# A layer norm's roots on VectorE instead of ScalarE, and another place in the queue for stored weights

**Profile.** The page is one execution under the profiler, slowest core; times in us unless marked ns, Lnnn a source line. Parts: engine busy times, 40 slices in busy tenths (PEclk is TensorE's granted clock), DMA queues, the critical chain, the costliest instruction groups (busy, mean ns, idle before and its releaser), DMA issues.

```text
span 2147.1 us, 42589 instructions
## 1 busy us (share of the span) xinstructions
PE 2071.9 (96%) x14032; PEld 1890.3 (88%) x14032; DVE 1794.9 (84%) x4646; ACT 1715.6 (80%) x3911; POOL 1652.7 (77%) x1845
## 2 busy tenths in 40 slices
PE   5999999999999999999999999999999999999998
PEld 4888888888999899998998999989989899988887
DVE  5889899888988888888888988888888888886643
ACT  2888888888888888888888888888888888894332
POOL 2878888788888888887888888888888888872332
PEclk8999999999999999999999999999999999999999
DMA  5433233233422222223322222224222222221000
GB/s 164 121 91 96 88 101 91 56 106 92 126 77 78 77 80 79 79 59 92 108 72 79 82 77 77 82 72 131 63 72 79 68 77 82 50 62 50 21 20 30
DMA packets 76825, 172.13 MB, mean 80 GB/s; under 512 B 11456, under 2 KB 28224, under 8 KB 72512
## 3 DMA queue, kind: packets, MB, share of 16 engines
q1 hardware_dynamic: 76608, 169.43, 27.3%
HBM read 78.16 MB, written 24.12 MB: 48 GB/s over the span
## 4 chain that ended last, share of the span: by engine, by line
PE 74%; DVE 8%; POOL 6%; ACT 5%; DMA 4%; issue 3%; SPq 0%; DVEq 0%; ACTq 0%; POOLq 0%
PE sc L580 27%; PE zp L580 20%; PE mb L580 12%; PE tp L642 9%; PE tp L580 3%; DMA swp<-raw 3%; POOL swp L1380 2%; POOL e_sb L1392 2%; PE zp L658 2%; DVE e_sb L1162 1%; ACT sg L863 1%; POOL qk L1385 1%; DVE acc L1185 1%; DVE raw L1133 1%; DVE wt L1020 1%
## 5 line engine op out<-in xcount | busy, mean ns | idle before, releaser
L1392 POOL TENSOR_TENSOR e_sb<-e_sb,sg 128x128 f32<-128x128 f32 (+7 forms) x512 | 684.9, 1338 | 149.9 <-ACT e_sb L869 149.9
L580 PE MATMUL sc<-qk 128*128 128x256 f32 (+2 forms) x2304 | 543.0, 362 | 12.5 <-POOL qk L1385 6.7
L580 PEld LDWEIGHTS sc<-qk 128*128 128x128 f32 x2304 | 375.0, 191 | 54.1 <-DVE neg_max L1168 8.7
L869 ACT ACTIVATE e_sb<-e_sb,neg_max 128x128 f32<-128x128 f32 (+7 forms) x512 | 398.3, 778 | 25.3 <-DVE neg_max L1168 25.1
L580 PE MATMUL zp<-wt,v_sb 128*128 128x256 f32 x3072 | 410.4, 283 | 7.6 <-DVE acc L1185 7.3
L580 PEld LDWEIGHTS zp<-wt,v_sb 128*128 128x128 f32 x3072 | 392.9, 191 | 22.2 <-issue 12.3
L1162 DVE CUSTOM_DVE_ANT_0 e_sb<-sc,sg 128x128 f32<-128x128 f32 (+7 forms) x512 | 383.6, 749 | 24.0 <-POOL sg L1373 22.3
L580 PE MATMUL mb<-xt,wqkv 128*128 128x512 f32 x1512 | 399.5, 400 | 1.7 <-DVE part L1135 1.1
L1020 DVE TENSOR_TENSOR wt<-tp,wt 128x128 fp32r<-128x128 f32 (+2 forms) x768 | 364.2, 502 | 15.3 <-ACT wt L840 15.0
L840 ACT ACTIVATE wt<-tp 128x128 fp32r<-128x128 f32 (+2 forms) x768 | 334.8, 455 | 52.0 <-PE tp L642 51.9
L1380 POOL TENSOR_TENSOR swp<-swp,part 128x512 f32<-128x512 f32 x256 | 335.2, 1309 | 45.1 <-DVE part L1135 26.4
(11 more groups left out here) (95 smaller groups left out, 2861.4 us busy)
## 6 DMA issues: line engine op xcount, KB each, us to landing
swp<-raw SPq DMA_DIRECT2D x512, 128.0 KB, 2.3
wqkv<-wqkv_kept SPq DMA_DIRECT2D x24, 1536.0 KB, 6.9
wqkv_kept<-wqkv SPq DMA_DIRECT2D x8, 1536.0 KB, 5.1
wo<-wo_kept SPq DMA_DIRECT2D x24, 512.0 KB, 3.3
w_stage<-w_attn SPq DMA_DIRECT2D x32, 256.0 KB, 3.1
bias_sb<-biases SPq DMA_DIRECT2D x32, 130.0 KB, 2.3
xn<-x SPq DMA_DIRECT2D x4, 1024.0 KB, 6.3
wo_kept<-wo SPq DMA_DIRECT2D x8, 512.0 KB, 6.5
```

Source lines behind the costliest of these rows:

```text
L580: last = nc.tensor.matmul(dst, stat[a], mov[c], start=start and n == 0, stop=stop and n == 2, skip_group_check=not check)
L869: nc.scalar.activation(e, e, ACT.Exp, bias=neg_max[:, tile % TILES:tile % TILES + 1]).then_inc(exp_ready, 1)
L1392: nc.gpsimd.tensor_tensor(e, e, sg_tile(tile), ALU.mult).then_inc(w_ready, 1)
```

**Timings so far.**

| | before |
|---|---|
| median of 3 runs | 2155.51 us |
| lowest, highest | 2151.37, 2156.35 us |
| the profiled execution's own time | 2149.38 us |
| its span | 2147.1 us |
| mean granted TensorE clock | 0.994 |
| PE busy | 2071.9 us (96%) |
| DVE busy | 1794.9 us (84%) |
| ACT busy | 1715.6 us (80%) |
| POOL busy | 1652.7 us (77%) |

**Computes.**

```python
def _layernorm(x, axis=-1, eps=1e-05):
    m = jnp.mean(x, axis=axis, keepdims=True)
    v = jnp.var(x, axis=axis, keepdims=True)
    return (x - m) / jnp.sqrt(v + eps)
...
scores = jnp.einsum('bqhd,bkhd->bhqk', q, k) / ATTN_SCALE
scores = jnp.where(causal[None, None], scores, jnp.zeros((), dtype=scores.dtype))
max_v = jnp.max(jnp.abs(scores), axis=-1, keepdims=True)
sgn = jnp.sign(scores)
attn_w = sgn * jnp.exp(sgn * scores - max_v)
attn = attn_w / (jnp.sum(jnp.abs(attn_w), axis=-1, keepdims=True) + 1e-06)
z = jnp.einsum('bkhd,bhqk->bqhd', v, attn)
out = jnp.einsum('bqhd,hdm->bqm', z, W_O) + b_O
...
x = x + _L0_attn_ref(_layernorm(x, axis=-1), ...)
x = x + _L0_ffn_ref(_layernorm(x, axis=-1), ...)
```

**Change tried.**

1. In the shares within attention the eight variances get epsilon in one operation (into the other half of `rstd`) in place of two. ScalarE's square roots and VectorE's two reciprocals go. In their place VectorE works out one over the root of all eight: an integer guess from the bits of the number, and three Newton steps of three operations each, one of the ten operations in each of ten slots running (`root_share`). The last of them signals `ln_rstd` for both halves. The roots ahead of batch 0 and in the feed-forward part stay on ScalarE.
2. The stores of kept weights of batch 0 are issued behind the half swap of slot 6 of an eight (slots 22 and 6 of an iteration, and slot 36 for the last pair), in place of just ahead of that of slot 5 (slots 20 and 36). The bytes are the same.

```diff
--- before.py
+++ after.py
@@ -103,7 +103,9 @@
 TURN_VP = {27: 0, 30: 1, 31: 2, 33: 3}
 LAST_SCALE = {27: (0, 1), 29: (2, 3)}
 NORM_SLOT = 2
-NORM_ROOT = 5 * TILES + 4
+NORM_ROOT = 5 * TILES + 3
+ROOT_STEPS = 3
+ROOT_GUESS = float(0x5F3759DF)
 
 
 EARLY_GU = {SLOTS - 2: 0, SLOTS - 1: 1, SLOTS: 2}
@@ -195,6 +197,7 @@
         stats = sb("stats", [P, 4 * HALVES, 6])
         mv = sb("mv", [P, 4 * HALVES, 2])
         rstd = sb("rstd", [P, 2, 4 * HALVES])
+        root_part = sb("root_part", [P, 2 * 4])
         xn = sb("xn", [P, TILES, DM])
 
 
@@ -249,6 +252,7 @@
         ln_var = sem("ln_var")
         ln_std = sem("ln_std")
         ln_rstd = sem("ln_rstd")
+        root_step = sem("root_step")
         xn_ready = sem("xn_ready")
         lt_ready = sem("lt_ready")
         lt_hi = sem("lt_hi")
@@ -481,10 +485,13 @@
                         take_waits(sp)
                         fetch_wo(m, k % 2)
 
-                ws = w_split_at(s - 1)
-                if ws and ws[1] == W_CHUNKS - 1 and not fetch:
-                    k = ws[0]
-                    keep_weights(it * ITER_WS + W_CHUNKS * (k + 3), g * 2 + k + 2, k % 2)
+                if not fetch and g is not None:
+                    if s == FIRST_SLOT + 1 and g > 0:
+                        keep_weights(it * ITER_WS + W_CHUNKS * 2, g * 2 + 1, 1)
+                    if s == FIRST_SLOT + 1 + 2 * TILES:
+                        keep_weights(it * ITER_WS + W_CHUNKS * 3, g * 2 + 2, 0)
+                    if s == LAST_SLOT and g == ITERS - 2:
+                        keep_weights(it * ITER_WS + W_CHUNKS * 4, g * 2 + 3, 1)
 
             def turn(b):
                 it = b * ITERS + ITERS - 1
@@ -914,10 +921,6 @@
                 norms = LAST_NORM if last else TURN_NORM
                 if turn is not None and s in norms:
                     norm_high(turn, (norms[s],), (norm_bank(norms[s], last),) * 2)
-                b = it // ITERS
-                if SLOTS * (it % ITERS) + s == NORM_ROOT + (TILES if b == BATCH - 1 else 0):
-                    for half in range(2):
-                        norm_root(2 * b + 2 + half, half)
                 ws = w_split_at(s) if split else None
                 if ws:
                     k, chunk = ws
@@ -1047,7 +1050,7 @@
 
             def norm_recip(n, col):
                 at = slice(4 * col, 4 * col + 4)
-                dve.wait_ge(ln_std, n + 1)
+                dve.wait_ge(ln_std, n + 1 if n < 2 else n + 1 - 2 * BATCH)
                 nc.vector.reciprocal(rstd[:, 0, at], rstd[:, 1, at]).then_inc(ln_rstd, 1)
 
             def norm_apply(n, col, i, tile, to):
@@ -1060,6 +1063,30 @@
                 for i, (tile, to) in enumerate(zip(tiles, outs)):
                     last = norm_apply(n, col, i, tile, to)
                 last.then_inc(xn_ready, 1)
+
+            def root_share(t, b):
+
+                k = t - NORM_ROOT - (TILES if b == BATCH - 1 else 0)
+                if not 0 <= k <= 3 * ROOT_STEPS:
+                    return
+                n, done = 2 * (b + 1), b * (3 * ROOT_STEPS + 1) + k
+                var, y, y_bits, y_part = rstd[:, 1, 0:8], rstd[:, 0, 0:8], rstd[:, 0, 0:8].bitcast(I32), root_part[:, :]
+                if k == 0:
+                    dve.wait_ge(ln_var, n + 2)
+                    nc.vector.tensor_scalar(y_bits, rstd[:, 1, 0:8].bitcast(I32), -0.5, ROOT_GUESS, ALU.mult, ALU.add)\
+                        .then_inc(root_step, 1)
+                    return
+                dve.wait_ge(root_step, done)
+                if k % 3 == 1:
+                    nc.vector.tensor_tensor(y_part, y, y, ALU.mult).then_inc(root_step, 1)
+                elif k % 3 == 2:
+                    nc.vector.scalar_tensor_tensor(y_part, y_part, -0.5, var, ALU.mult, ALU.mult).then_inc(root_step, 1)
+                else:
+                    nc.vector.scalar_tensor_tensor(y, y_part, 1.5, y, ALU.add, ALU.mult).then_inc(root_step, 1)
+                    if k == 3 * ROOT_STEPS:
+                        dve.wait_ge(root_step, done + 1)
+                        take_waits(dve)
+                        dve.sem_inc(ln_rstd, 2)
 
             def norm_share(t, b):
 
@@ -1087,11 +1114,8 @@
                     for j in (2 * step - 4, 2 * step - 3):
                         norm_aggr(n + j // 4, j // 4, j % 4)
                 if step == 5:
-                    for half in range(2):
-                        norm_var(n + half, half)
-                if step == 6:
-                    for half in range(2):
-                        norm_recip(n + half, half)
+                    dve.wait_ge(ln_aggr, n * 4 + 8)
+                    nc.vector.tensor_scalar(rstd[:, 1, 0:8], mv[:, 0:8, 1], EPS_LN, None, ALU.add).then_inc(ln_var, 2)
                 if 7 <= step <= (10 if final else 14):
                     j = step - 7
                     done = norm_apply(n + j // 4, j // 4, j % 4, xn[:, j, :], xs[:, j, :] if final else xn[:, j, :])
@@ -1240,6 +1264,7 @@
                 if turn is not None and s - 1 in norms:
                     norm_low(turn, (norms[s - 1],), (norm_bank(norms[s - 1], last),) * 2)
                 norm_share(SLOTS * (it % ITERS) + s, it // ITERS)
+                root_share(SLOTS * (it % ITERS) + s, it // ITERS)
                 if last and s in LAST_SCALE:
                     dve.wait_ge(lt_ready, turn * (2 * KD) + KD)
                     take_waits(dve)
```

**Outcome.** New time over old: 0.995, so faster.

The changed kernel takes 2143.52 us (median of 5 runs, 2141.22 to 2147.44), the kernel before 2155.51 us (2151.37 to 2156.35); the ratio is 0.995 with a 95% interval of 0.9936 to 0.9963. Timed a second time it took 2144.37 us against 2152.3 us: 0.9959, 0.9945 to 0.9972. It is 9 to 11 us faster by these ratios.

A forecast was written before the change was run, and what follows sets the result against it. The prediction took TensorE to be the limit in attention. It summed 7.8 + 3 + 1 - 0.5 = 11.3 us, kept 10.5, and forecast 2145 us, 2139 to 2151 in 8 cases of 10.

The forecast's parts named there:

- The roots leave TensorE without work: Around the four roots in attention, ScalarE's table loads leave TensorE idle by way of GpSimd: 7.8 us to win.
- The clock term: At two of the four roots TensorE's granted clock is 0.91: another 3.6 us, of which 3 counted.
- VectorE's extra operations: Up to six more VectorE operations of about 0.17 us in each batch, spread over ten slots: 0.5 us back.
- The kept weights: Batch 0's stores of kept weights, moved behind the swap of slot 6, have two slots without a swap: 1 us won.
- The other side: GpSimd and ScalarE take the slack, waiting VectorE steps delay score work: nothing won, 2156 us; within 0.3% given 0.22.

**Why the time came out as forecast, and its parts did not.**

The forecast was 2145 us, 10.5 us less than before; measured were 2143.52 us, a ratio of 0.995 (0.9936 to 0.9963). The main cause, though, is not the one forecast. The stores of kept weights win about 6 us: with their new place alone the kernel took 2147.06 us against 2152.2 us (0.9971, 0.9959 to 0.9984). With the roots moved to VectorE and the stores left in place it took 2150.47 us (0.9994, 0.9984 to 1.0004), which is 1.3 us and not clear of zero. Two terms were mis-sized in opposite directions and mostly cancelled; that the total came out is luck.

**The roots leave TensorE without work: 7.8 us, and 3 us of clock. Right.** With the eight square roots in attention replaced by copies in the same places, so that only eight table loads of 1.28 us disappear, the kernel took 2140.62 us against 2152.2 us: 10.3 us, for 10.8 forecast. TensorE was then busy 20.00 us of 20 at three of the four roots. The clock term was right to be counted: in the two traces with ScalarE's roots in attention (the kernel before, and the one with the stores alone moved), TensorE stood still 1.66 to 1.68 us in one piece at each of the eight roots, and at five of them 3.4 us at 1.2 in place of 2.4 GHz followed (granted clock 0.91 in the window of 20 us). In three other kernels there was no dip at any of the twelve places: with copies for the roots, with the Newton operations left out, and with the slot of VectorE's longest step left free (it is told of below). So the same gap may bring a dip or not, and a dip is worth about 1.7 us when it comes; what decides it isn't settled here. The Trainium skill, page ScalarE: Activation LUTs, section What ACT_TABLE_LOAD costs, gives 1283 ns for the load and another 1380 ns of drain for every switch. This case's trace agrees with the first (1.28 us) and shows no second: load, roots and load fill 215.03 to 217.92 us without a gap, and the exponential starts at 217.94.

**VectorE's extra operations: 0.5 us back. Wrong, and the step that failed.** It took six more operations in each batch at about 0.17 us each; they are seven (one for epsilon and ten for the root, in place of four), but the price of one is what was wrong. The three kinds of Newton operation took 16.3 us in 36 (means 0.57, 0.41 and 0.38 us), because some did not finish until a product of GpSimd had ended: the longest took 2.08 us for eight columns, and all 13 that took over 0.3 us ended 0.02 to 0.03 us behind the end of a GpSimd operation. VectorE was busy 18.7 us longer in the whole kernel. With the nine Newton operations of each batch left out of the changed kernel, the four stretches of slots around the roots were 10.7 us shorter than in the kernel before; with them, 2.9 us shorter. So the price was 7.7 us by the traces, and 9 us by the timed runs of copies against steps (10.3 us won with the copies, 1.3 with the steps). By times, the changed kernel without those operations took 2138.09 us (0.994, 0.9925 to 0.9954), only 2 to 4 us below the change by ratio (5 to 6 by medians); how much of the 7.7 us reaches the end in a typical run is therefore less certain than that it is many times 0.5. The Trainium skill has a row that bears on this: GPSIMD Engine Reference, section Specifications, says that GpSimd's ways into SBUF are shared with VectorE, with contention for operations with two SBUF inputs or in a 2-port mode. The trace agrees as far as it goes: the held Newton operations have two inputs in SBUF, and beside GpSimd's products a low part with an input in PSUM keeps its usual time (`zt`, 0.41 to 0.43 us in all 256 cases of the kernel after, 132 of them while one GpSimd operation ran throughout). A `tensor_scalar` with one input in SBUF was held as well (1.29 us at its longest); no trace shows in which mode it ran. No run here separates the inputs' places by experiment.

**The largest part of that price was one operation in one slot.** In batch 0 VectorE also splits weight chunks, and one Newton operation stood between such a split and the accumulation that TensorE's bank waits for. It was held 2.08 us, TensorE waited 3.0 us (1.0 us without Newton operations), and its clock then dipped; the slot was 2.05 us longer than before and the next one 0.9 us. With this slot left free of a step in batch 0, and the rest of its chain one slot later, the kernel took 2139.65 us, beside 2144.37 us for the change on the same chip. Of these 4.7 us, 3.2 lie in batch 0's root stretch; the rest lies where nothing was edited and may be chance. The forecast had reasoned from the average: "spread over ten slots in which it is busy 18 of 20 us". The time was lost in the one slot where it was not spread.

**The kept weights: 1 us. Wrong, by a factor of six.** The forecast had looked at a number nearer to the size, GpSimd's 12.1 us of waits for swaps in batch 0, but sized the term by TensorE's idle time in the 15 us behind each store (0.1 to 1.4 us). But the stall reaches TensorE later. The 2.44 us that GpSimd waited at 133.96 us passed to ScalarE's copies (1.35 us) and VectorE's low part (2.00 us), and only then to TensorE (0.58 us at 137.41 us, 0.66 at 141.78). The stretch of ten slots behind that store fell from 39.5 to 37.3 us, and TensorE's idle time in it from 3.4 to 2.0 us. The difference lies in two slots of the kernel before, from 133.5 to 139.4 us (1.05 us) and from there to 145.8 us (1.35 us), less 0.26 in the next; the 15 us behind the store, issued at 124.7 us, end before the second.

**The other side.** The forecast's case for the other side was that the kernel would stay at 2156 us if a chain of waiting VectorE steps delayed the score work. VectorE's steps did delay it, though by being held beside GpSimd's work and not by waiting for one another. With the stores left in place they ate nearly all that the roots won (9 of 10.3 us); the stores made up for it.

What stays open: the traces also differ by up to 3.6 us in stretches that no edit touches (slots 98 to 166, 200 to 296, 330 to 418 and 458 to 511), some of it with a dip of the clock near 1905 or 1940 us. The parts, 1.3 and 6.2 us, add up to 7.5 us. The whole change won 10.8 us in one comparison (8.0 to 13.8) and 8.8 in the other (6.0 to 11.8), so the sum lies just outside the first interval and inside the second, and the parts are uncertain by over 2 us each themselves. Whether the two halves help each other beyond their sum isn't settled.

**What to carry to other kernels.**

A small operation costs its own length only if nothing holds it. Before work goes to VectorE, look for the GpSimd operations that run beside it and for what stands right behind it in the same slot, and keep it out of the slot in which another engine waits for what stands behind it. Price a transfer that delays another by the waits of the engine that uses it, and follow the stall until it reaches the bounding engine, some slots later. When a forecast is met, time the parts alone: here an error of about 8 us and one of 5 us hid each other.

**What the runs showed of the hardware.**

- A VectorE operation over 128x8 numbers in SBUF takes 0.15 us, or up to 2.08 us when a GpSimd product over 128x1024 is under way; it ended 0.02 us behind that product, and did the same in three traces (2.082, 2.081 and 2.079 us). In the kernel after, all 13 of 36 such steps that took over 0.3 us ended 0.02 to 0.03 us behind a GpSimd operation. The split of a weight chunk right ahead of it, with both inputs in SBUF, took 1.43 us beside GpSimd.
- GpSimd's product is no fixed time either: that of 1024 columns took 2.57 us there (2.59 us in the same place without the Newton operations, so they aren't what lengthened it) and 2.14 us at 135.21 us in the kernel before.
- A gap of 1.66 to 1.68 us in TensorE's work, the same at eight roots, was followed by 3.4 us at 1.2 in place of 2.4 GHz at five of them and by nothing at three. Behind a gap of 3.01 or 3.02 us the dip came in three traces of three. It cost 1.7 us (8 us at a granted clock of 0.79), so an idle gap can cost up to double its length.
